# Two W1 chunks ahead of G u, half of x Wv ahead of the third; G's cast behind the exponentials, y by halves; last group reordered; long rows

### What is the reference?

```python
q, k = split(x @ Wqk); v = x @ Wv                     # layer 0
w = mask * sum(q * (adj @ (k * mask)), -1) / 16       # one score per node
x1 = layernorm(x + softmax(w)[:, None] * v)
H = (adj != 0)                                        # layer 1, G = D^-1 H B^-1 H^T
h = relu(G @ (x1 @ W1.T) + b1)
h = layernorm(h) * gamma + beta
y = layernorm(x1 + G @ (h @ W2.T) + b2)
```

### What does the change do?

W1 chunks 0 and 1 now follow each other and G u comes behind both; half of x Wv and the transpose of the softmax stand ahead of W1 chunks 2 and 3 in every step. ScalarE does relu of chunk 1 ahead of the exponentials, the cast of G behind them, and the scaling of y in two halves. VectorE takes `base_rows` ahead of `softmax_max`, `final_sum` behind the first low part, half of the residual and its statistics ahead of `final_stats`. The low part of W2 loses its two zero columns, the high part's rows get longer, and spacers are put between tiles. In the last full step and the last group, z has banks of its own and no wait for `u0`, GpSimd takes `x1_rstd` ahead of `square_blocks`, and statistics, norms and stores go in other pieces and orders.

```diff
-        w2_hi, w2_lo = sb("w2_hi", [P, HC, W2N], F32R), sb("w2_lo", [P, HC, W2N], F32R)
+        w2_hi, w2_lo = sb("w2_hi", [P, HC, W2ROW], F32R), sb("w2_lo", [P, HC, D], F32R)   # W2ROW = D + P
+        sb("spacer_x", [P, 16])
...
 # TensorE
-            def step(g, n, last, early=()):
+            def step(g, n, last, end=False):
                 t_product(n)
                 z_product(g)
                 s_product(n, ps_s)
-                w1_product(g, (0,))
+                w1_product(g, (0, 1))
                 w_transpose(n)
                 if last:
                     c2_split_product(last)
-                w1_product(g, (1,))
                 g_product(n)
-                if early:
-                    v_product(n, early)
-                    p_transpose(n)
+                v_product(n, HALVES[0])
+                p_transpose(n)
                 w1_product(g, (2, 3))
-                if not early:
-                    p_transpose(n)
-                v_product(n, ALL[len(early):])
+                v_product(n, HALVES[1])
...
-            z_product(end)
+            z_product(end, ps_last_zt)
...
 # ScalarE
                 if old:
-                    final_norm(old)
+                    final_norm(old, HALVES[0])
                 hidden(g, 0)
...
+                hidden(g, 1)
+                softmax_exp(n)
                 if m:
                     gp_high(g)
-                softmax_exp(n)
-                hidden(g, 1)
                 squares(g, 0)
+                if old:
+                    final_norm(old, HALVES[1])
                 hidden(g, 2)
...
 # VectorE
                 dots(n)
-                softmax_max(n)
                 if last:
                     base_rows(last)
+                softmax_max(n)
+                hidden_low(g, 0)
+                if last:
                     final_sum(last, read=read)
-                hidden_low(g, 0)
                 softmax_scale(n)
                 degrees(n)
                 hidden_low(g, 1)
...
-                if last:
+                residual(n, HALVES[0])
+                x1_stats(n, HALVES[0])
+                if last and m:
                     final_stats(last)
                 hidden_low(g, 2)
-                if last:
+                if last and m:
                     final_aggregate(last)
                 hidden_low(g, 3)
-                residual(n, HALVES[0])
-                x1_stats(n, HALVES[0])
-                if last:
+                if last and m:
                     final_bias(last)
                 residual(n, HALVES[1])
...
 # GpSimd, late only in the last full step
                 square_pair(g, 1)
+                if late:
+                    x1_rstd(n)
+                    pool.wait_ge(s["nmr1_ready"], n.n + 1)
                 square_blocks(g)
-                x1_rstd(n)
```

More of the change, by code:

```diff
@@ L40, in build_program @@
     W2N = D + 2
+    W2ROW = D + P
     N1 = N + 1
@@ L100, in build_program @@
         x1 = sb("x1", [P, 2, GR, D])
+        sb("spacer_z", [P, 104])
         zt_hi, zt_lo = sb("zt_hi", [P, DC, GN], F32R), sb("zt_lo", [P, DC, GN], F32R)
@@ L112, in build_program @@
         u0 = sb("u0", [P, GR, W2N])
+        sb("spacer_u", [P, 24])
         u = sb("u", [P, GR, D])
@@ L155, in build_program @@
         ps_last_q = ps[:, 7, :].rearrange("p (g n) -> p g n", g=GR)
+        ps_last_zt = ps[:, 2:4, :]
         ps_end = ps[:, 4:6, :].rearrange("p a (b d) -> p (a b) d", d=D)
@@ L227, in store, with store_one @@
                     stored[g.par], 16)
-            def store_half(g, ks, sem, count):
+            def store_one(g, k, sem, count):
                 sp.wait_ge(sem, count)
-                sp.dma_start(out[g.n, :, ks[0]:ks[-1] + 1, :], y[:, g.par, ks[0]:ks[-1] + 1]).then_inc(
-                    stored[g.par], 16)
+                sp.dma_start(out[g.n, :, k:k + 1, :], y[:, g.par, k:k + 1]).then_inc(stored[g.par], 16)
             first = Group(0, 0)
@@ L260, in _, with split_product @@
             store(Group(0, NG - 2))
-            store_half(Group(0, NG - 1), HALVES[0], s["y_ready"], (NG - 1) * GR + 2)
-            store_half(Group(0, NG - 1), HALVES[1], s["y2_ready"], 2)
+            store_one(Group(0, NG - 1), 2, s["y2_ready"], 1)
+            store_one(Group(0, NG - 1), 3, s["y2_ready"], 2)
             sp.wait_ge(stored[0], 16 * (NG // 2))
-            sp.wait_ge(stored[1], 16 * (NG // 2 + len(HALVES) - 1))
+            sp.wait_ge(stored[1], 16 * (NG // 2 + 2))
         @block.tensor
         def _(pe):
-            def split_product(o, w, m, first, last):
+            def split_product(o, w, m, first, last, low=None):
                 for j, (a, b) in enumerate(((1, 0), (0, 1), (0, 0))):
-                    mm = nc.tensor.matmul(o, w[a], m[b], start=first and j == 0, stop=last and j == 2)
+                    mm = nc.tensor.matmul(o if low is None or b == 0 else low, w[a], m[b], start=first and j == 0,
+                                          stop=last and j == 2)
                 return mm
@@ L351, in v_product, with z_product @@
                         mm.then_inc(s["v_done"], 2)
-            def z_product(g):
+            def z_product(g, o=ps_zt):
                 pe.wait_ge(s["gp_ready"], g.n + 1)
-                wait(pe, s["u0_ready"], g.n * GR)
+                if g.n < NG - 1:
+                    wait(pe, s["u0_ready"], g.n * GR)
                 for k in range(GR):
@@ L359, in z_product @@
                     for c in range(DC):
-                        mm = nc.tensor.matmul(ps_zt[:, c, k * N:(k + 1) * N], x1[:, g.par, k, c * P:(c + 1) * P],
+                        mm = nc.tensor.matmul(o[:, c, k * N:(k + 1) * N], x1[:, g.par, k, c * P:(c + 1) * P],
                                               gp[:, g.par, k, :], start=True, stop=True)
@@ L365, in w1_product @@
                 for hc in hcs:
-                    if hc == 2:
+                    if hc == 2 and g.n < NG - 1:
                         wait(pe, s["f_ready"], g.n * GR)
@@ L379, in w1_product, with w2_product @@
                     mm.then_inc(s["w1_done"], 1)
-            def w2_product(g, k):
+            def w2_product(g, k, split=False):
                 if k >= 2:
@@ L384, in w2_product @@
                 for hc in range(HC):
+                    if split and hc == HC - 1:
+                        q_transposes(g, ps_q)
                     if k == 0:
@@ L388, in w2_product @@
                                        (h_hi[:, hc, k * N:(k + 1) * N], h_lo[:, hc, k * N:(k + 1) * N]),
-                                       (w2_hi[:, hc, :], w2_lo[:, hc, :]), hc == 0, hc == HC - 1)
+                                       (w2_hi[:, hc, 0:W2N], w2_lo[:, hc, :]), hc == 0, hc == HC - 1,
+                                       ps[:, W2_BANK[k], 0:D])
                 mm.then_inc(s["w2_done"], 1)
@@ L401, in w2_last @@
                 for hc in range(HC):
-                    if hc == HC - 1:
-                        pe.wait_ge(s["h_ready"], g.n * HC + HC)
-                        q_transposes(g, ps_last_q)
                     pe.wait_ge(s["h_lo_ready"], g.n * HC + hc + 1)
                     for k in range(GR):
+                        if hc == HC - 1 and k == 2:
+                            pe.wait_ge(s["h_ready"], g.n * HC + HC)
+                            q_transposes(g, ps_last_q)
                         mm = split_product(ps[:, LAST_BANK[k], 0:W2N],
                                            (h_hi[:, hc, k * N:(k + 1) * N], h_lo[:, hc, k * N:(k + 1) * N]),
-                                           (w2_hi[:, hc, :], w2_lo[:, hc, :]), hc == 0, hc == HC - 1)
+                                           (w2_hi[:, hc, 0:W2N], w2_lo[:, hc, :]), hc == 0, hc == HC - 1,
+                                           ps[:, LAST_BANK[k], 0:D])
                         if hc == HC - 1:
@@ L459, in step @@
                     w2_product(g, k)
-                q_transposes(g, ps_q)
-                w2_product(g, 3)
+                if not end:
+                    q_transposes(g, ps_q)
+                w2_product(g, 3, end)
             first = Group(0, 0)
@@ L480, in _ @@
                     step(Group(it, k), Group(it, k + 1), Group(it - 1, k + 1))
-            step(Group(0, NG - 2), Group(0, NG - 1), Group(0, NG - 3), HALVES[0])
+            step(Group(0, NG - 2), Group(0, NG - 1), Group(0, NG - 3), True)
             end = Group(0, NG - 1)
-            z_product(end)
+            z_product(end, ps_last_zt)
             pe.wait_ge(s["r1_ready"], NG * GR)
@@ L503, in t_copy, with zt_high @@
                 nc.scalar.copy(tt[:], ps_t).then_inc(s["tt_ready"], 1)
-            def zt_high(g):
+            def zt_high(g, zt=ps_zt):
                 act.wait_ge(s["z_done"], g.n + 1)
                 for c in range(DC):
-                    nc.scalar.copy(zt_hi[:, c, :], ps_zt[:, c, :]).then_inc(s["zt_hi_ready"], 1)
+                    nc.scalar.copy(zt_hi[:, c, :], zt[:, c, :]).then_inc(s["zt_hi_ready"], 1)
             def hidden(g, hc):
```

(81 more changed lines are left out.)

2 lines of the change are left out of this document (removed).

### Where does the old version spend its time?

The page is one execution under the profiler, slowest core; times in us unless marked ns, Lnnn a source line. Parts: engine busy times, 40 slices in busy tenths (PEclk is TensorE's granted clock), DMA queues, the critical chain, the costliest instruction groups (busy, mean ns, idle before and its releaser), DMA issues. The chain is left out here.

```text
span 406.6 us, 8038 instructions
## 1 busy us (share of the span) xinstructions
PE 394.6 (97%) x2696; PEld 357.6 (88%) x2696; DVE 336.5 (83%) x1098; ACT 283.5 (70%) x499; POOL 218.0 (54%) x200
## 2 busy tenths in 40 slices
PE   7999999999999999999999999999999999999893
PEld 6889989999898999989899998989999898999681
DVE  3477898897979889798988979798897979887875
ACT  3549575868859586885958678595868859584672
POOL 1835456565555656555565655556565555644122
PEclk9999999999999999999999999999999999999999
DMA  8821407140441615044161513416160441411102
GB/s 258 307 74 42 167 3 207 54 171 37 96 165 54 206 54 184 24 110 151 54 206 55 164 44 93 168 54 206 54 183 25 97 164 54 155 54 27 52 1 104
DMA packets 19489, 44.50 MB, mean 109 GB/s; under 512 B 4340, under 2 KB 4468, under 8 KB 19444
## 3 DMA queue, kind: packets, MB, share of 16 engines
q1 hardware_dynamic: 19016, 43.20, 32.4%
q10 hardware_dynamic: 432, 0.79, 0.5%
HBM read 35.56 MB, written 8.42 MB: 108 GB/s over the span
## 5 line engine op out<-in xcount | busy, mean ns | idle before, releaser
L271 PE MATMUL ps<-w_hi,h_lo 128*128 128x258 f32 x256 | 74.0, 289 | 0.0
L271 PE MATMUL ps<-w_hi,h_hi 128*128 128x258 f32 x256 | 73.0, 285 | 0.0
L271 PE MATMUL ps<-w_lo,h_hi 128*128 128x258 f32 x256 | 72.3, 282 | 0.0
L999 POOL TENSOR_TENSOR q<-sq 128x512 f32<-128x512 f32 x31 | 43.2, 1395 | 41.2 <-ACT sq L520 41.2
L271 PE MATMUL ps<-zt_hi,w_lo 128*128 128x512 f32 x128 | 53.6, 419 | 0.0
L513 ACT ACTIVATE h<-ps,vec_cols 128x512 f32<-128x512 f32 x64 | 43.8, 685 | 13.1 <-PE ps L271 11.4
L988 POOL TENSOR_TENSOR u_lo<-u,u_hi 128x512 fp32r<-128x512 f32 x28 | 36.2, 1291 | 29.4 <-ACT u_hi L527 24.9
L271 PE MATMUL ps<-zt_hi,w_hi 128*128 128x512 f32 x128 | 50.7, 396 | 0.0
L271 PE MATMUL ps<-zt_lo,w_hi 128*128 128x512 f32 x128 | 50.5, 395 | 0.0
L543 ACT ACTIVATE x<-r,nmr,rstd 128x256 f32<-128x256 f32 x64 | 33.3, 591 | 23.2 <-DVE nmr L722 23.2
L271 PEld LDWEIGHTS ps<-w_lo,h_hi 128*128 128x128 f32 x256 | 48.8, 191 | 0.0
(11 more groups left out here) (132 smaller groups left out, 1110.9 us busy)
## 6 DMA issues: line engine op xcount, KB each, us to landing
xt_in<-in_xt SPq DMA_DIRECT2D x16, 512.0 KB, 7.5
x_in<-in_x SPq DMA_DIRECT2D x16, 512.0 KB, 7.1
out_x<-y SPq DMA_DIRECT2D x15, 512.0 KB, 2.6
at_in<-in_adj_t SPq DMA_DIRECT2D x16, 256.0 KB, 5.2
a_in<-in_adj SPq DMA_DIRECT2D x16, 256.0 KB, 5.4
mask_in<-in_nodemask SPq DMA_DIRECT2D x16, 256.0 KB, 6.0
dn_rows<-dn_dram SPq DMA_DIRECT2D x16, 256.0 KB, 4.7
f<-in_w_t SPq DMA_DIRECT2D x2, 512.0 KB, 9.1
```

Of the source, the lines that this page charges most:

```text
L271: mm = nc.tensor.matmul(o, w[a], m[b], start=first and j == 0, stop=last and j == 2)
L999: Q.tensor_tensor(q1[:, half, :], sq[:, 2 * half, :], sq[:, 2 * half + 1, :], ALU.add).then_inc(s["q1_ready"], 1)
```

### What were the times without the change?

| what | value |
|---|---|
| median of 3 runs | 408.18 us (408.17 to 408.29) |
| profiled execution | 408.4 us |
| its span | 406.6 us, granted clock 0.998 |
| TensorE matmul busy | 394.6 us, 97% |
| TensorE weight load busy | 357.6 us, 88% |
| VectorE busy | 336.5 us, 83% |
| ScalarE busy | 283.5 us, 70% |
| GpSimd busy | 218.0 us, 54% |
| DMA moved | 44.50 MB, mean 109 GB/s |

### Did it help?

New time over old: 1.0858, so slower.

| what | before | after |
|---|---|---|
| median | 408.20 us | 443.14 us (442.51 to 444.08) |
| ratio after / before | | 1.0858 (1.0845 to 1.087) |
| profiled execution | 408.4 us | 442.51 us |
| its span | 406.6 us | 440.7 us |
| one middle step, from t to t | 23.7 us | 26.04 us |

The account below looks back on a forecast made before the run. The prediction took TensorE as busy without a gap, with GpSimd's chain delaying each next t: 408.2 us plus 5.3 lost in the loop minus 3.3 won at the end gives 410.2 us, between 402.5 and 414.

Parts of the forecast that it names:

- TensorE is busy without a gap but has little slack at the hand-over to t: Middle of the kernel: six steps of 23.74 us without a gap, the low part of x ready 0.4 us before t.
- GpSimd's chain (final rstd, two adds, the first norm's rstd) sets when t can start, 0.4 us a step later: Loop: t 0.15 us later, plus 0.3 us from final rstd's later input; step about 24.15 us, 5.3 us lost in 13 steps.
- moving G u and the casts only adds slack where waits cost nothing: Loop: the later G u and casts were said only to add slack to waits that cost nothing now; no time counted.
- the last full step of the kernel before shows what the new order does: Last full step before: last W1 matmul 15.80 us into the step; from this, next t possible 23.9 us after the last.
- the narrower and longer rows of W2 bring next to nothing: W2 products: two dropped columns are 0.6 us, but lie where TensorE would now wait, so no gain in the loop.
- the end gets 3.3 us shorter: End of the kernel: last group's W1 about 2 us earlier, halves in last norm and store perhaps 1 us; 3.3 us won.
- the 2 us that were forecast: End: with z's own banks and the first norm's rstd ahead of the second add, last group's W1 starts about 2 us earlier.
- halves in the last norm and in the store bring 1 us: End of the kernel: doing the last norm and the store in halves was to save perhaps 1 us.

### Why was the prediction wrong: VectorE had no slack for a wait?

The prediction said 410.2 us (402.5 to 414), slower; the kernel took 443.1 us. The direction was right, the size was off by a factor of 17: of the loop's 13 steps it expected 5.3 us and they cost 30.1 (23.75 us each before, 26.06 after). A step goes here from one t, its first product on TensorE, which reads the low part of x, to the next; the dots are VectorE's sums that make the new scores.

**That TensorE is busy without a gap but has little slack at the hand-over to t: right.** The low part of x was ready 0.4 us before t. After the change t waits 1.07 us for it in 13 steps.

**That GpSimd's chain (final rstd, two adds, the first norm's rstd) sets when t can start, 0.4 us a step later: wrong, and this is the step that failed.** It is VectorE's list. Its timeline follows the order in which its instructions are written, and from the dots on the new scores to the low part of x it had 16.68 us, 15.5 of them busy, in a step of 23.71 us, of which another 6.8 us go from a t that has waited to the dots: 0.2 us of slack. Beyond that, each wait put into the list and each instruction that gets longer lengthens the step one for one. After the change the stretch is 19.22 us and the step 26.04 us. GpSimd's power for the first norm waited 0.81 us for VectorE there, and not VectorE for it. With nothing but the final norm's bias moved behind the low part of x, the kernel took 432.7 us, 10.5 us less: in each step VectorE had waited 0.99 us for GpSimd's final rstd and then taken 1.17 us for that one instruction. Of these 2.16 us a step only 0.8 came back, since GpSimd's chain was the limit once they were away: with the final rstd moved back as well the kernel took 425.6 us. The prediction had the final rstd late and the final bias behind it in its hands, and counted the delay on GpSimd alone, not on the engine that waits for it.

**That moving G u and the casts only adds slack where waits cost nothing: wrong, and this term, put at nothing, was the largest.** It was read from TensorE's side, where the order before had no waits. But the transpose of the scores goes behind W1 chunk 1 too, and what follows it on VectorE goes with it. The kernel before with only W1 chunk 1 ahead of G u took 434.9 us, 26.8 us more; VectorE idled 1.87 us instead of 0.47 us for the transposed scores in each step, and its second low part of h fell together with an add of GpSimd's. In eight of 13 steps it was held there (1.8 us instead of 0.68), and these steps took 25.9 us against 24.9 for the others. With only half of x Wv moved it took 421.9 us, 13.8 us more, as W1 chunks 2 and 3 and with them the third and fourth low part of h come later. TensorE's whole new order, and nothing else, took 442.4 us: **the main cause of the 34.9 us is TensorE's new order, which starves and delays VectorE's in-order list inside the stretch that the next t waits for.** In the full change the new orders of ScalarE and VectorE take away the largest of these waits and put others in their place; together with the new layout and the new end they win nothing (443.1 against 442.4 us).

**That the last full step of the kernel before shows what the new order does: wrong in use.** It did show the later W1 chunks. But there VectorE has no final norm ahead of the low part of x, and G u still stands ahead of chunk 1. So the step's cost was read from a case with less work in VectorE's stretch and without the move that costs most.

**That the narrower and longer rows of W2 bring next to nothing: right.** The layout alone took 407.0 us against 408.0.

**That the end gets 3.3 us shorter: wrong in sign.** From the last t to the end the span shows 55.3 us instead of 53.1. Of the kernel after, TensorE's last t and its last G u, and VectorE's `nmr` of the last group but one:

```profile
385.44 0.50 PE L276 MATMUL ps<-xt_hi,m_lo 128*128 128x512 f32 x1 [1.07 <-DVE xt_lo L654]
```

```profile
432.15 2.23 PE L428 MATMUL ps<-u,gp 128*128 128x256 f32 x8 [3.59 <-DVE u L789]
```

```profile
429.62 0.16 DVE L839 SCALAR_TENSOR_TENSOR nmr<-mv,rstd 128x4 f32<-128x4 f32 x1 [1.26 <-POOL rstd L1021]
```

The parts of the end, in us (G u, the product of G with the result u of W2, is a group's last large one):

| kernel | last t to the last group's W1 | W1 to its G u | G u to the end of the span |
|---|---|---|---|
| before | 29.6 | 15.0 | 8.5 |
| before, with half of x Wv moved ahead | 29.8 | 15.0 | 8.4 |
| before, with W1 chunk 1 ahead of G u | 31.6 | 15.0 | 8.5 |
| before, with TensorE's whole new order | 31.6 | 15.0 | 8.4 |
| after | 29.4 | 17.3 | 8.5 |

W1 chunk 1 ahead of G u makes the last full step later by 2.0 us too. The rest of the change wins 2.2 us of that back: z of the last group no longer waits (1.5 us), and the softmax's transpose in the last full step waits 0.90 us instead of 1.77. So about the 2 us that were forecast are there, but they only make good what the new order loses. The other step, that halves in the last norm and in the store bring 1 us, is the one that turns the sign: the last part takes 8.5 us in both kernels, and the part ahead of it gets 2.3 us longer. There TensorE sits idle for 3.59 us for u, and VectorE has the final norm of the group before ahead of the last group's statistics and waits 1.26 us in it for GpSimd. That this order is the cause is read from the trace; no run puts it back alone.

**What stays open.** How much of the loss are waits and how much are instructions that GpSimd holds up was read from traces; only the 1.0 us a step of one held low part of h, above, is seen with and without in one kernel. In the profile after, the longer `p_row`, `h_lo` and `nmr` are 0.52, 0.62 and 0.37 us a step, and the added waits of the same stretch 0.99 and 0.18 us. The 17.6 us that are left with both moves undone were not tried either; in the trace of that kernel, 17.0 us longer than before, 11.5 us lie in the 13 steps, nearly all with a wait of about 0.5 us for the softmax, 1.9 us ahead of them and 3.6 us in the end.

### To carry to other kernels

Before work is reordered on the engine that is busy at 97%, measure the slack of every engine that has to answer within the step: take the stretch from the work that the main engine releases to the work that releases it again, sum it with its waits, and compare it with the step. Here VectorE was busy for 20.8 of the 23.7 us of a step, but had a slack of 0.2 us and not of 2.9: 1.1 us of its idle time were short pauses inside that stretch, and the rest lay outside it, where it can't help. A late result costs where it is awaited in an in-order list, and everything behind it moves, wanted or not; put what nobody needs in this step behind what the main engine waits for.

### What did the runs show of the hardware?

- VectorE's instructions with two operands in SBUF get longer when GpSimd's element-wise work is already running, by up to what is left of it: a low part of h (128x512) takes 0.68 us alone, and 1.30, 1.78 and 1.82 us over GpSimd's adds of 1.27 to 1.29 us; a bias of 128x4 takes 0.16 us alone and up to 1.17. The residual with one operand in PSUM took 0.87 us beside an add and without one. The Trainium skill, page "SBUF — State Buffer", section "Who interferes with whom", says that a VectorE instruction with two SBUF inputs contends with a GpSimd instruction that reads SBUF, and that the shared ports are an exclusive lock, where the order of issue decides who is blocked. The trace agrees: the bias that began at 223.38 us and took 1.17 ended with GpSimd's add, at 224.54.
- It goes the other way too, and 0.02 us can decide it. In the kernel with only W1 chunk 1 ahead of G u, a low part of h and an add of GpSimd's start that close together; either the low part takes 1.82 us and the add 1.29, or the low part 0.68 and the add 1.85. The steps of one trace then differ by 1.0 us.
- So the order on GpSimd moves VectorE's durations. `p_row`, a TENSOR_SCALAR on four partitions, took 0.27 us before and 0.79 us after, with no change of its own.
- The new layout (rows of W2's high part 1,536 bytes apart instead of 1,032, 256 columns instead of 258 in a third of its products, three spacers) was worth 1.0 us of 408; a step went from 23.75 to 23.64 us on the mean of 13. Which part of it that is was not tried.
